# A Mamba layer on one core: the next batch's decay rates made inside the state loop, silu ahead of copies, helper stages one chunk later

**Trace summary.** One profiled execution on the slowest core, in us unless ns is written; L12 is line 12 of the kernel. 1 busy time (PEld: TensorE's weight loads), 2 busy tenths in 40 slices (PEclk: granted clock), 3 DMA queues, 4 the chain that ended last, 5 costly groups with the idle time before them and its releaser, 6 DMA issues.

```text
span 5057.9 us, 94975 instructions
## 1 busy us (share of the span) xinstructions
PE 4274.7 (85%) x38312; PEld 1803.5 (36%) x38312; DVE 3205.9 (63%) x4725; ACT 2792.2 (55%) x5084; POOL 1160.8 (23%) x1278
## 2 busy tenths in 40 slices
PE   4888867878887677764999999999999999999995
PEld 2334334434344344441233333333222222424343
DVE  4777534453453456625977776767779999686831
ACT  2767633131322222222976767676888988676761
POOL 2221011010100033422141414141102123150413
PEclk7999988798887777766999999999999999999997
DMA  2222001000000000001110101010111111101000
GB/s 78 54 57 57 10 23 32 4 22 1 21 2 0 7 1 0 1 29 45 46 46 8 46 15 39 14 39 15 40 21 47 46 46 21 39 15 39 15 2 17
DMA packets 100293, 133.95 MB, mean 26 GB/s; under 512 B 48194, under 2 KB 60994, under 8 KB 99348
## 3 DMA queue, kind: packets, MB, share of 16 engines
q1 hardware_dynamic: 99860, 127.92, 10.2%
HBM read 63.50 MB, written 54.00 MB: 23 GB/s over the span
## 4 chain that ended last, share of the span: by engine, by line
PE 65%; DVE 18%; ACT 5%; issue 5%; POOL 3%; DMA 2%; SPq 2%; POOLq 0%; DVEq 0%; ACTq 0%
PE ps L1058 14%; PE ps L1031 8%; DVE stream_max_pieces L1236 7%; PE ps L1088 6%; PE ps L1043 5%; PE ps L1135 5%; PE ps L544 3%; PE ps L1754 2%; PE ps L503 2%; PE ps L2435 2%; PE ps L2392 1%; PE ps L254 1%; DVE mamba_conv_sum L2713 1%; SPq L820 1%; PE ps L524 1%
## 5 line engine op out<-in xcount | busy, mean ns | idle before, releaser
L1236 DVE TENSOR_REDUCE stream_max_pieces<-ps 128x2 f32<-128x1024 f32 x1536 | 1808.3, 1216 | 409.6 <-PE ps L1043 404.4
L1153 ACT ACTIVATE stream_probs<-ps 128x512 f32<-128x512 f32 x3072 | 1655.7, 597 | 484.7 <-PE ps L1031 465.7
L1058 PE MATMUL ps<-stream_probs,stream_v 128*16 128x256 f32 x12288 | 983.9, 393 | 20.5 <-issue 19.8
L1043 PE MATMUL ps<-stream_k_stack,stream_q_stack 48*128 48x512 bf16 x3072 | 643.6, 393 | 98.1 <-DVE stream_max_pieces L1236 65.4
L1031 PE MATMUL ps<-stream_q_stack,stream_k_stack 51*128 51x512 bf16 x3072 | 655.4, 394 | 13.7 <-ACT stream_probs L1153 9.3
L683 DVE TENSOR_REDUCE alibi_max_pieces<-ps 128x2 f32<-128x1024 f32 (+3 forms) x384 | 355.2, 952 | 141.0 <-PE ps L528 131.9
L1058 PEld LDWEIGHTS ps<-stream_probs,stream_v 128*16 128x16 f32 x12288 | 202.7, 94 | 650.8 <-issue 429.9
L624 ACT ACTIVATE alibi_probs<-ps 128x512 f32<-128x512 f32 (+3 forms) x768 | 334.1, 493 | 177.6 <-PE ps L509 142.8
L1031 PEld LDWEIGHTS ps<-stream_q_stack,stream_k_stack 51*128 51x128 bf16 x3072 | 172.8, 93 | 722.4 <-ACT stream_probs L1153 582.7
L308 POOL CAST stream_negmax_parts<-stream_negmax_t 128x32 bf16<-128x32 f32 x96 | 20.1, 209 | 1438.7 <-DVE stream_negmax_t L1225 1404.0
L1088 PE MATMUL ps<-stream_x1T,stream_w 128*128 128x512 f32 x512 | 282.6, 642 | 0.0
(11 more groups left out here) (415 smaller groups left out, 5415.8 us busy)
## 6 DMA issues: line engine op xcount, KB each, us to landing
stream_q_terms_dram<-stream_q_parts SPq DMA_DIRECT2D x72, 256.0 KB
stream_k_terms_dram<-stream_k_parts SPq DMA_DIRECT2D x72, 256.0 KB
stream_q_stack<-stream_q_terms_dram SPq DMA_DIRECT2D x96, 192.0 KB, 4.3
stream_k_stack<-stream_k_terms_dram SPq DMA_DIRECT2D x96, 192.0 KB, 4.4
delta_v_shifted<-delta_v_padded SPq DMA_DIRECT2D x64, 158.0 KB, 3.5
alibi_q_terms_dram<-alibi_q_parts SPq DMA_DIRECT2D x24, 256.0 KB
alibi_k_terms_dram<-alibi_k_parts SPq DMA_DIRECT2D x24, 256.0 KB
alibi_q_stack<-alibi_q_terms_dram SPq DMA_DIRECT2D x32, 192.0 KB
```

The source lines that it names most:

```text
L1043: ins = e.matmul(c.ps[:, mbank(key) + r, :], qs[R, buf, pair, qt * P:(qt + 1) * P], ks[R, buf, pair, kh * 512:kh * 512 + 512], start=True, ...
L1058: ins = e.matmul(c.ps[32 * j:32 * j + 16, 7, Q], v[:, b % 2, kt, GH * g + j, :], pr[:, (u + j // 2) % RP, j % 2, Q], start=(n == 0 and k = ...
L1153: e.activation(pr[:, u % RP, r, :], c.ps[:, ebank(key), :], ACT.Exp, scale=SCALE).then_inc(s_ed, 1)
L1236: e.tensor_reduce(mx[:, j % 2, kh, 4 * pair + qt % 4, :], c.ps[:, mbank(key):mbank(key) + 2, :], AXX, ALU.max).then_inc(s_md, 1)
```

**Starting point.**

| | us |
|---|---|
| median of three runs (5045.69 to 5065.26) | 5062.58 |
| the profiled execution | 5059.64 |
| its span, first to last instruction | 5057.9 |
| the Mamba layer in it, first instruction to last residual | 1699.50 to 2261.20 |
| mean granted TensorE clock of the span | 0.889 |

**Computes.**

```python
zxbcdt = u @ W_in.T                      # u: normalised input
z, xBC, dt = split(zxbcdt)               # 256, 512, 8 columns
dt = softplus(dt + dt_bias)              # 4 heads forward, 4 backward
x, BC = split(silu(conv(xBC) + conv_b))
def step(state, (x_t, dt_t, B_t, C_t)):  # forward, and backward in time
    state = state * exp(A * dt_t) + x_t[..., None] * B_t
    return state, sum(state * C_t)
y = shift(y_forward) + shift(y_backward) + x * (x @ fc_D.T + Dp)
y = norm_w * y / rms(y) * silu(z)
out = y @ W_out.T
```

**Change tried.** Calls move, and nothing is computed differently.

- POOL: `rates(0, 1)` comes into the prologue. In the scan `rates(b, s + 2)` stands at step s instead of `rates(b, s + 1)`; `rates(n, 0)` and `rates(n, 1)` stand in the state loop behind the addition of chunks 1 and 2. `diag(b)` goes from the start of the next scan to step 5 of the state loop, `weighted(n)` from step 6 to behind the addition of chunk 7.
- DVE: half the taps of batch 0 go from the prologue into steps 0 to 2 of the first scan. The taps of batch n start one step later, 11 of them in the scan instead of 14; the residual stands behind taps, `dt_first` at step 6. All eight gated products stand at step 3.
- ACT: the gate of batch 0 goes ahead of the third projection's copy, two silus of batch 0 into steps 2 and 4 of the first scan. In the state loop the silus stand ahead of the copies of `intra`, one at step 0 and one at step 1.
- PE: in the prologue the gate's matmuls go ahead of the third projection, 7 turn-overs are left of 15. In the scan `normed`, three projections and the first two transposes of y come one step later. In the state loop the projections and sums of batch n stand ahead of `intra`.

```diff
--- before
+++ after
@@ -2274,8 +2274,10 @@
   INTRA_AT = ((0, 1), (2, 3), (4, 5), (6,), (7,), (), (), ())
-  TAPS_AT = ((), (), (), (0, 3), (3, 6), (6, 9), (9, 12), (12, 14),
-         (14, 16), (16, 18), (18, 20), (20, 22), (22, 24), (24, 26), (26, 28), ())
+  TAPS_AT = ((), (), (), (), (0, 3), (3, 6), (6, 9), (9, 11),
+         (11, 14), (14, 17), (17, 20), (20, 22), (22, 24), (24, 26), (26, 28), ())
+  FIRST_TAPS_AT = ((14, 19), (19, 24), (24, 28))
+
@@ -2349,7 +2351,10 @@
       elif q == 2:
-        e.wait_ge(s_dt, b + 1)
+        if b:
+          e.wait_ge(s_dt, b + 1)
+        else:
+          e.wait_ge(s_zc, 2)
       else:
@@ -2364,17 +2369,22 @@
     def project_z(b, r):
-      if r == 0:
+      if r:
+        e.wait_ge(s_zc, 2 * b + 1)
+      elif b:
         e.wait_ge(s_pjc, 4 * (b + 1))
       else:
-        e.wait_ge(s_zc, 2 * b + 1)
+        e.wait_ge(s_dt, 1)
       for t in range(4):
...
       e.wait_ge(s_a, b + 1)
-      e.wait_ge(s_zc, 2 * (b + 1))
+      if b:
+        e.wait_ge(s_zc, 2 * (b + 1))
+      else:
+        e.wait_ge(s_pjc, 4)
       for k in range(2):
@@ -2484,34 +2494,35 @@
     project_dt(0)
-    for q in (2, 3):
-      e.wait_ge(s_cv, TAPS * (q - 1))
-      project(0, q)
     project_z(0, 0)
     project_z(0, 1)
-    sums(0)
-    for k in range(15, 27):
+    e.wait_ge(s_cv, TAPS)
+    project(0, 2)
+    for k in range(TAPS + 2, 2 * TAPS):
       e.wait_ge(s_cv, k)
       turn_over(1)
-    turn_over(3)
+    e.wait_ge(s_cv, 2 * TAPS)
+    project(0, 3)
+    sums(0)
+    turn_over(2)
     for b in range(B):
...
         if n < B:
-          if s == 1:
+          if s == 2:
             normed(n)
-          if s in (2, 3):
-            project(n, s - 2)
+          if s in (3, 4):
+            project(n, s - 3)
           if s == 5:
             project_dt(n)
-          if s == 6:
+          if s == 7:
             project(n, 2)
         if b:
-          if s in (3, 4):
-            turned(b - 1, 2 * (s - 3))
-            turned(b - 1, 2 * (s - 3) + 1)
+          if s == 4:
+            for q in range(4):
+              turned(b - 1, q)
           if s == 5:
@@ -2523,8 +2534,6 @@
           state(b, s)
-        for k in INTRA_AT[s]:
-          intra(b, k)
         if n < B:
@@ -2532,6 +2541,8 @@
             sums(n)
+        for k in INTRA_AT[s]:
+          intra(b, k)
         if s:
@@ -2616,14 +2627,12 @@
     softplus(0)
+    gate(0, 0)
+    gate(0, 1)
     projected(0, 2)
...
     activated(0, 1)
-    gate(0, 0)
-    gate(0, 1)
-    activated(0, 2)
-    activated(0, 3)
     for b in range(B):
@@ -2631,28 +2640,27 @@
           squares(b - 1)
+        if b == 0 and s in (2, 4):
+          activated(0, 2 + (s - 2) // 2)
         if n < B:
-          if s == 1:
+          if s == 2:
             normed(n)
-          if s in (2, 3):
-            projected(n, s - 2)
-          if s == 6:
+          if s in (3, 4):
+            projected(n, s - 3)
+          if s == 7:
             projected(n, 2)
-        if b and s in (3, 4):
-          turned(b - 1, 2 * (s - 3))
-          turned(b - 1, 2 * (s - 3) + 1)
+        if b and s == 4:
+          for q in range(4):
+            turned(b - 1, q)
         if s in (6, 7):
...
       for s in range(NC_):
-        for k in INTRA_AT[s]:
-          intra(b, k)
         if n < B:
-          if s == 0:
-            activated(n, 0)
-            activated(n, 1)
+          if s in (0, 1):
+            activated(n, s)
           if s == 1:
@@ -2779,7 +2789,7 @@
     dt_second(0)
-    taps(0, 2, 28)
+    taps(0, 2, 14)
     for b in range(B):
@@ -2791,14 +2801,17 @@
           normed(n)
-        if b and s in (3, 4):
-          gated(b - 1, HALF * (s - 3))
+        if b and s == 3:
+          gated(b - 1, 0)
+          gated(b - 1, HALF)
+        if b == 0 and s < 3:
+          taps(0, *FIRST_TAPS_AT[s])
+        if n < B:
+          taps(n, *(TAPS_AT[s] or (0, 0)))
         if b and s == 5:
...
           residual(b - 1, 1)
-        if n < B:
-          taps(n, *(TAPS_AT[s] or (0, 0)))
-        if n < B and s == 5:
+        if n < B and s == 6:
           dt_first(n)
@@ -2873,17 +2886,15 @@
     rates(0, 0)
+    rates(0, 1)
     weighted(0)
...
       for s in range(NC_):
-        if s == 0:
-          if b:
-            diag(b - 1)
-          if n < B:
-            moments(n)
-        if s < NC_ - 1:
-          rates(b, s + 1)
+        if n < B and s == 0:
+          moments(n)
+        if s < NC_ - 2:
+          rates(b, s + 2)
         if b and s == 2:
@@ -2892,12 +2903,13 @@
           added(b, s)
+        if s == 5:
+          diag(b)
         if n < B:
-          if s == 6:
+          if s in (1, 2):
+            rates(n, s - 1)
+          if s == 7:
             weighted(n)
-          if s == 7:
-            rates(n, 0)
-    diag(B - 1)
     inverse(B - 1)
```

**Effect.** New time over old: 0.9911, so faster.

The changed kernel took 5010.73 us (median of 6 runs, 5000.30 to 5026.58) against 5060.23 us for the kernel before on the same chip: a ratio of 0.9911, 95% interval 0.9889 to 0.9934. That lies in the forecast range, 2 us under the forecast. Run again beside the experiments, the ratio was 0.9914 (0.9883 to 0.9945).

The account below looks back on a forecast made before the run. The prediction took the Mamba layer to be bound by waits, the largest PE's decays waiting 53.4 us for POOL's rates. Terms -13 + 0 - 9 - 16 - 6 - 4 - 1.5 = -49.5 gave 5013 us, range 4989 to 5036.

Parts of the forecast that it names:

- Sum: All seven terms over the Mamba layer: -49.5 us, from the profiled 5059.64 us; forecast 5013 us, chance 0.60.
- Prologue, -13: Before the first scan: 14 taps instead of 28 run ahead of the first decay; -13 us, ends -8 and -15.
- First scan, 0: Scan of batch 0: takes the other 14 taps and four more table loads; 0 us, ends -4 and +8.
- Loops, -3 each: End of three state loops: early rates remove a 7.56 us wait, partly paid back by moved POOL operations; -9 in all.
- Rival 1: Loops and scans: POOL's work is moved, not hidden, and the loops' ends give nothing; -31.5 us, or 5031; chance 0.14.
- Heads, -8 each: Scans 1 and 2, first to fourth decay: 30.8 us falls to 23, second decay no longer waiting; -16 in all.
- Rest of scans 1 and 2, -3 each: Fourth decay to state loop: fewer taps and one PE wait instead of two; -6 in all, bounds -8 and +3.
- Scan 3, -4: Last scan: loses the diagonal from POOL's start but takes the weighting; -4 us, ends 0 and -7.
- Tail, -1.5: After the last scan: the diagonal goes to step 5, where later additions queue behind it; -1.5 us, ends 0 and -3.6.
- Rival 2: Scans: denser matmuls raise PE's clock, sparing two decays and a projection the lower level; -18 us, 4995; chance 0.16.
- Rivals 3 and 4: Scans and loops: 3, PE stays at the lower clock, 5103, chance 0.03; 4, early rates come late, 5050, chance 0.07.

Follow-up runs that it names:

- GpSimd's order alone: Kernel before with only POOL's new order: rates two chunks ahead, next batch's first rates and diagonal in the state loop, weighting behind it; ratio 0.9992.
- the two products cut: Changed kernel with POOL's weighting of the gate and product by the diagonal done on an eighth of their columns; ratio 0.9891.
- helpers at their old steps: Changed kernel with transposes, projections, gating and the taps that follow them at the steps of the kernel before; 5048.8 us, ratio 0.9985.
- both moves that were tried: Changed kernel with the diagonal's product behind the loop's last addition (ratio 0.9914), or with the gate's weighting in step 6 of the scan (0.9936).

**Why the prediction was right, point by point.**

- **Sum.** -49.5 forecast, -49.5 by the medians; the layer lost 46.1 in the profiles. That the first two agree to a tenth is luck: the interval of the ratio is 11 us either way, and the second time the medians differed by 43.7. The terms are less right than the sum, since their misses cancel: -2.2 us in the prologue, +1.9 in the first scan, +5.4 in the three loops, -2.0 in scan 3, +2.2 in the tail, and -2.0 in scans 1 and 2.
- **Prologue, -13:** -15.2 and -14.3 in two profiles, alone -16.4. The walk held from the first tap on: from there to the first decay it took 45.0 us and takes 31.5, 13.5 less. That the gain still passes the forecast's end of -15 is not the change's doing: ahead of the first tap, where nothing differs, the 16 matmuls of the step sizes took 3.58 us in the profile before and 1.95 in every other. The weighting's 4.1 us of stretched taps came out as 4.3 to 5.2 when it was taken out. **First scan, 0** with ends -4 and +8: +1.9 and +3.4; six table loads lie in it, where one did (the forecast has four more).
- **Loops, -3 each:** -0.7, -1.4 and -1.6. This is the step that failed, in three of its terms, which partly cancel. "Two rates (1.9 each) delay the decayed x of chunks 3 and 4 by some 1 us net": with GpSimd's order alone the loop pays 9.5 us, of which the long taps are 3.2 (3.6 forecast), so some 6 fall to the rates' delay and to PE at the lower clock behind it. The three taps that left the scan were put at nothing, since they fill DVE's idle time: without them the loops are 2 us shorter. And the 3.3 us that PE gains from the projection ahead of the narrow matmuls was put down as absorbed by POOL and DVE: undone together with ScalarE's order, the loops are 4 to 6 us longer. Rival 1, that POOL's work is moved and not hidden, is in part what the loops show: with the two products cut they are 2 to 5 us shorter.
- **Heads, -8 each:** -8.6. The walk was right to a microsecond (third decay at 17.3 for 16.6, fourth at 22.1 for 23; the root took 2.62 for 1.7). What it did not say is that the early rates alone give 2.4, and that the rest of the change without them, with the transposes' later step, gives 5.7.
- **Rest of scans 1 and 2, -3 each:** 40.6 to 37.3 us. **Scan 3, -4:** -6.0, but not through the diagonal, as the step said: with GpSimd's order alone it is 1.5 longer, with all but that order 45.6, and with the helpers at their old steps 53.3.
- **Tail, -1.5:** +0.7. The diagonal stands ahead of two additions as said, and with GpSimd's order alone the way to the last gating is 1.6 us shorter, as forecast. In the whole change it is 0.3 shorter, and the output projection behind it takes 4.89 us instead of 3.91. The clock that was granted up to the last gating is 0.50, where it was 0.54 before and with GpSimd's order alone; why it fell stays open.
- **Rival 2:** the granted clock of scans did rise, 0.78 to 0.87, and PE's busy time fell from 48.0 to 43.4 us. But the first and third decay still run at or near the lower level (3.57 and 3.43 us; 1.88 at the higher), and where the scans are long again (helpers at old steps) the grant is 0.78: the runs do not separate it from the shorter gaps. **Rivals 3 and 4** did not come: no stage but the first scan and the tail grew, and the first two decays are early.

As to the cause, the forecast booked heads and loops, 25 us, on GpSimd's early rates. Taken out of the change, GpSimd's order costs 6 to 9 us; the helpers' steps cost 22 to 25, the silus' place 15 to 18. These add up to 43 to 52 us, and with the prologue to more than the gain, so the parts are not independent. For GpSimd's order both sides were run: alone it gives the layer nothing that is its own, and its removal costs 6 to 9 us, because early rates help only where nothing else stands in front of the decays that use them. The other parts were not run alone, but for the prologue. All these lengths come from one profile each (two of the changed kernel, 2.7 us apart), and by the medians GpSimd's order is worth nothing that can be told either way.

**What to carry to other kernels.**

When a wait goes, look at the next instruction in the same queue and ask what it waits for; here it was a transpose on the same chain, and the earlier work gained nothing until it was moved back by one step. Moving a long GpSimd product was worth nothing, in both moves that were tried, because a two-input VectorE instruction stood beside it in its new place too; in the layer's length, cutting the two products down was worth nearly all that was cut. And put a part of a change on the chip alone and take it away alone: for GpSimd's order the one answer was nothing and the other 6 to 9 us.

**What the runs showed of the hardware.**

- GpSimd and VectorE stretch each other even over short work: the normalisation, eight small operations with one tensor as input, took 5.20 us beside two rates and 2.13 without them (the first two took 1.81 and 1.93 us, about a rates operation each, and the others 0.33 to 0.34), and the root of 8 columns took 2.62 beside the weights and 1.67 otherwise. Three rates took 9.61 beside VectorE and 5.7 alone. The lock that the Trainium skill describes (SBUF — State Buffer, Who interferes with whom) names that form of VectorE operation, `tensor_scalar`, among those that can contend, and these numbers agree with it; the forecast had it at the end of a range only ("the normalisation meets the rates on the way").
- In the profiles of the kernels above the layer begins between 1684.2 and 1719.3 us, although nothing ahead of it differs. A gain of 10 us in this layer is plain in the stages and lost in the medians.
